# A graph layer whose rows are gathered by index: seven tiles per turn from lane tables in place of five, and the gather's indices loaded turn by turn

## The chip, the core and the metric

One core of a Trainium2 chip. The metric is the device time of one execution in microseconds; the median of three runs of the kernel before is 3563.18 us (3562.52 to 3563.67).

## What is computed

```
h   = relu(layernorm(x))                      # 12500 nodes x 64
msg = gelu(concat(h[src], edge) @ W1 + b1)    # 400000 edges, 16 edge features
msg = msg @ W2 + b2
agg = segment_sum(msg, dst)                   # dst is sorted, src is random
u   = concat(h, agg) @ W3 + b3
out = x + h + gelu(layernorm(u) * ln_scale + ln_bias)
```

All in float32. The largest part of the data is `h[src]`: 400000 rows of 64 floats, picked at random from a table of 12500. The kernel keeps `table = h @ W1[0:64]` in HBM, so that a fetched row only needs the product of the edge's features added to it before the gelu. W2 is applied after the sum over the edges, to the 12500 sums.

## The kernel before

**Chunks and tiles.** The edges are cut into 625 chunks of T = 5 tiles of 128 edges. For each chunk:

- its rows are brought into `rows[:, k, :]` (128 x 320), one of five slots k in a ring, or slot 5 for a dense chunk;
- PE makes the edge product (`edge_part`, `super_edge_part`, line 944) in PSUM;
- DVE adds it to the rows (the *argument*, `argument`, line 1223, and `part_argument`, line 1241);
- ACT takes the gelu (the *message*, `message`, line 778) and then copies five index columns into `idx` for the chunk that will use the slot next (line 781);
- DVE has made a one-hot of the destinations (`one_hot`, line 1245), and PE multiplies messages by it (`windows`, line 988);
- DVE adds the result to the running sums (`add_window`, line 1259), behind `move` (line 1251).

**How rows come.** There are three ways:

1. *Gather.* POOL issues one indirect DMA per tile (`gather`, line 653): 128 rows of 256 bytes. It waits until the indices of the slot are ready.
2. *Lane tables* (a *dense tile*). The table stands in SBUF as `lanes`, split into a high and a low part, as 128 partitions x A1 = 14 nodes x G = 7. For a tile, DVE makes a one-hot of 128 x 14 x 128 in two halves (`lane_one_hot`, line 1305, one *lane one-hot* per half), PE runs a *burst* of 14 matmuls of 448 columns for each half (`burst`, line 1018), and DVE *picks* the right one of the seven from PSUM with a mask and a reduction (`pick`, lines 1323 and 1328).
3. *Single rows and columns.* For one tile per turn SP and ACT issue 128 small DMAs, one row each (`fetch_rows`, lines 505 and 738), and for one more tile ACT copies 128 columns of a transposed table (line 742); PE folds these into the edge product (line 956). SP does its part in seven *batches* of 16 rows, ACT in nine.

**Turns.** Ten rounds of six chunks come first (they also build the lane tables), then 14 chunks one by one, then 50 *turns* of 11 chunks, and one last chunk. In a turn the chunks at places p = 0, 1, 3, ..., 10 are gathered (steps d = 0 to 9), and the chunk at p = 2 (`TURN`) is dense: three of its tiles come from the lane tables, one from the single rows, one from the columns. Two more dense tiles fill the last tile of the gathered steps `SPARE` = 1 and `SPARE2` = 9, so that POOL gathers four tiles there and five elsewhere: 48 per turn. So five dense tiles per turn, ten bursts, one to each step: while turn s runs, the tiles of turn s + 1's dense chunk are made.

**Order.** All five engines run orders written out by hand, and wait for each other by semaphores. DVE issues the argument of chunk c + 1 within chunk c, ahead of the addition of chunk c. In a chunk PE does the edge product of the next chunk, then the burst, then the windows. POOL starts a slot when the message of five steps before has been read. SP's queue in a turn: half of the edge features (line 458) at p = 0 and at p = 6; the parity row at p = 1; the side edges at p = 2 (line 411); a batch of rows at each of p = 3 to 9 (line 505); the lanes' keys in two parts (`next_key`, line 474), of four tiles and one.

The indices of all gathered chunks are loaded once, at the start (`src_all`, 1410 KB).

## Time and profile before

| | us |
|---|---|
| median of three runs | 3563.18 |
| profiled execution | 3564.47 |
| its span (first to last instruction) | 3562.7 |
| PE busy | 2741.0 |
| POOL busy | 2640.2 |
| DVE busy | 1744.8 |
| ACT busy | 1708.7 |

The mean granted clock of TensorE in it is 0.882 of full speed. "Busy" counts instructions from start to end; issuing DMAs on SP and ACT is not counted. The page's chain follows the work that ended last back to what released it. A timeline row gives the start, the length, the engine, the line, and in brackets how long the engine had been idle and what ended that.

### The profile page before, as it was taken

The numbers are of one execution on the slowest core, as the hardware profiler recorded it, in microseconds if no ns is written. First come the engines' busy times: TensorE is split into PE (matmuls) and PEld (weight loads), VectorE is DVE, ScalarE is ACT, GpSimd is POOL, SyncE is SP. The second block draws the span as 40 slices with busy tenths as digits, with TensorE's granted clock in tenths as the row PEclk, the third lists the DMA queues.
The fourth block names the chain that finished last, engine by engine and source line by source line (L and its number), as shares of the span: only waits on it lengthen the run. The fifth ranks groups of instructions, "written<-read, shape, count | busy, mean of one in ns | idle before, by whom it ended". The sixth has DMA issues, their size and how long they took to land.

```text
span 3562.7 us, 88095 instructions
## 1 busy us (share of the span) xinstructions
PE 2741.0 (77%) x15345; PEld 2214.0 (62%) x15346; DVE 1744.8 (49%) x3766; ACT 1708.7 (48%) x7694; POOL 2640.2 (74%) x2795
## 2 busy tenths in 40 slices
PE   2556677878887878787888887878887887888786
PEld 2344466666666666666666666666666666666666
DVE  5532344545455445454545454455454545455455
ACT  3221245555555455555554545455545554545532
POOL 7777777777777777777777777777777777777771
PEclk8655699999899999999999999899999999989895
DMA  7233312121212121112121212112221122221113
GB/s 211 64 71 85 67 39 44 39 44 39 42 40 42 40 43 40 42 39 43 38 41 40 42 41 42 40 42 40 41 41 42 40 42 40 42 41 41 41 36 75
DMA packets 207472, 174.70 MB, mean 49 GB/s; under 512 B 79527, under 2 KB 149161, under 8 KB 207046
## 3 DMA queue, kind: packets, MB, share of 16 engines
q0 software_dynamic: 89360, 94.15, 14.7%
q1 hardware_dynamic: 116365, 79.82, 8.3%
q10 hardware_dynamic: 1702, 0.24, 0.0%
q8 instruction: 16, 0.26, 0.0%
q14 instruction: 29, 0.24, 0.0%
HBM read 157.71 MB, written 16.25 MB: 49 GB/s over the span
## 4 chain that ended last, share of the span: by engine, by line
POOL 54%; issue 22%; PE 6%; ACT 6%; ACTq 4%; DMA 3%; DVE 2%; DVEq 2%; POOLq 1%; SPq 0%
POOL rows L653 53%; ACT cols L742 4%; PE psum L1018 3%; DMA rows<-table,idx 3%; ACTq L377 2%; POOL table_T L642 2%; ACTq L738 1%; PE psum L1093 1%; ACT msg L778 1%; PE psum L988 1%; DVEq L1265 1%; ACTq L742 1%; ACT idx L781 1%; DVE rows L1223 0%; DVEq L1262 0%
## 5 line engine op out<-in xcount | busy, mean ns | idle before, releaser
L653 POOL DMA_INDIRECT rows<-table,idx x2720 | 2577.0, 947 | 829.4 <-issue 811.4
L1018 PE MATMUL psum<-lanes,lane_hot 128*128 128x448 f32 x7140 | 1764.9, 402 | 23.4 <-issue 23.1
L742 ACT ACTIVATE cols<-table_T,parity 128x1 f32 x6400 | 1235.9, 280 | 879.2 <-issue 879.2
L1018 PEld LDWEIGHTS psum<-lanes,lane_hot 128*128 128x128 f32 x7140 | 1445.2, 207 | 292.2 <-issue 110.6
L988 PE MATMUL psum<-hot,msg 128*65 128x64 f32 x6250 | 534.3, 237 | 595.0 <-DVE hot L1245 567.8
L988 PEld LDWEIGHTS psum<-hot,msg 128*65 128x65 f32 x6250 | 470.4, 149 | 803.8 <-DVE hot L1245 769.5
L1223 DVE TENSOR_TENSOR rows<-rows,psum 128x320 f32<-128x320 f32 x464 | 223.4, 481 | 798.3 <-DMA rows<-table,idx 789.0
L1245 DVE TENSOR_TENSOR hot<-dst_all,psum 128x320 f32<-128x320 f32 x625 | 304.8, 488 | 588.6 <-issue 588.5
L1305 DVE TENSOR_TENSOR lane_hot<-key,psum 128x896 fp32r<-128x896 int32 x510 | 550.8, 1080 | 0.0
L778 ACT ACTIVATE msg<-rows 128x320 f32<-128x320 f32 x564 | 262.4, 465 | 601.1 <-DVE rows L1223 558.0
L944 PE MATMUL psum<-w_edge,edge 81*128 81x320 f32 x1000 | 398.5, 481 | 31.2 <-issue 30.7
L1259 DVE TENSOR_TENSOR sums_all<-sums_all,psum 65x64 f32 x625 | 135.8, 217 | 174.4 <-PE psum L988 162.2
L944 PEld LDWEIGHTS psum<-w_edge,edge 81*128 81x128 f32 x1000 | 156.5, 197 | 37.7 <-issue 37.4
L1251 DVE TENSOR_TENSOR dst_all<-dst_all,psum 128x5 f32 (+1 forms) x625 | 99.2, 159 | 142.0 <-issue 138.4
L1328 DVE TENSOR_REDUCE rows<-picked 128x64 f32<-128x448 f32 x255 | 158.1, 620 | 8.7
L1323 DVE TENSOR_TENSOR picked<-psum,mask 128x448 f32<-128x448 f32 x255 | 157.4, 617 | 0.0
L781 ACT COPY idx<-src_all 128x5 int32 (+1 forms) x564 | 110.5, 196 | 69.5
L939 PE MATMUL psum<-w_edge,edge 81*128 81x320 f32 x128 | 77.5, 704 | 15.1 <-issue 15.1
L785 ACT ACTIVATE msg<-rows 128x320 f32<-128x320 f32 x51 | 24.0, 471 | 131.7 <-DVE rows L1339 131.7
L642 POOL DMA_INDIRECT table_T<-in_x,side_all x50 | 55.2, 1104 | 15.1 <-issue 15.1
L1241 DVE TENSOR_TENSOR rows<-rows,psum 128x320 f32<-128x320 f32 x100 | 48.8, 488 | 28.8 <-DMA rows<-table,idx 17.3
L956 PEld LDWEIGHTS psum<-fold,cols 128*128 128x128 f32 x100 | 20.2, 252 | 61.5 <-ACT cols L742 61.5
(140 smaller groups left out, 674.4 us busy)
## 6 DMA issues: line engine op xcount, KB each, us to landing
rows<-table SPq DMA_DIRECT2D x5600, 0.2 KB
rows<-table,idx POOLq DMA_INDIRECT x2720, 2.5
edge<-in_edge_t SPq DMA_DIRECT2D x100, 200.0 KB
key<-key_dram SPq DMA_DIRECT2D x51, 256.0 KB
rows<-table ACTq DMA_DIRECT2D x800, 0.2 KB
key<-key_dram SPq DMA_DIRECT2D x51, 64.0 KB, 3.3
parity<-parity_dram SPq DMA_DIRECT2D x100, 32.0 KB
table_T<-table SPq DMA_DIRECT2D x7, 448.0 KB, 4.4
```

The source lines that it names most:

```text
L653: nc.gpsimd.indirect_dma_start(out=rows[:, k, t * H:(t + 1) * H], out_offset=None, in_=table[0:N, :], in_offset=bass.IndirectOffsetOnAxis( ...
L742: one = nc.scalar.activation(cols[:, e:e + 1], table_T[:, bass.ds(node, 1)], ACT.Copy, scale=parity[:, e:e + 1])
L778: nc.scalar.activation(msg[:, at, :, 0:H], rows[:, k, :].rearrange("p (t h) -> p t h", h=H), ACT.Gelu_apprx_tanh).then_inc(msg_ready, 1)
L781: nc.scalar.copy(idx[:, k, :], src_all[:, bass.ds((n + SLOTS) * T, T)]).then_inc(idx_ready, 1)
L944: nc.tensor.matmul(ps_edge[at][:, 0:T * H], edge[:, (d + SLOTS) % STEPS, :], w_edge[:], start=True, stop=True).then_inc(u_ready, 1)
L988: last = nc.tensor.matmul(ps_seg[0:H + 1, 0:W], msg[:, at, t, :], hot[:, t, :], start=(t == 0), stop=(t == T - 1))
L1018: last = nc.tensor.matmul(ps_dense[t][:, 0:G * H], lane_hot[half][:, a - lo, :], lanes[:, a, piece, :], start=(a == 0 and piece == 0), sto ...
L1223: nc.vector.tensor_tensor(rows[:, k, :], rows[:, k, :], ps_edge[at][:, 0:T * H], ALU.add).then_inc(z_ready, 1)
L1245: nc.vector.tensor_tensor(hot[:], rel_c.rearrange("p (t a) -> p t a", a=1).broadcast_to([P, T, W]), iota_t, ALU.is_equal).then_inc(hot_rea ...
L1305: nc.vector.tensor_tensor(lane_hot[half][:], key[:, t * P:(t + 1) * P].rearrange("p (a e) -> p a e", a=1).broadcast_to([P, hi - lo, P]), p ...
L1323: nc.vector.tensor_tensor(picked_v, ps_dense[t][:, 0:G * H].rearrange("p (h a) -> p h a", a=G), mask[:, t, :].rearrange("p (h a) -> p h a" ...
L1328: nc.vector.tensor_reduce(rows[:, k, to * H:(to + 1) * H], picked_v, AX.X, ALU.add).then_inc(dense_ready, 1)
```

## The change

- Seven dense tiles per turn (`TD` = 7) in place of five. Three go to the dense chunk as before, four to the last tile of steps 0, 1, 2 and 8 (`FAR_TARGETS`; those of steps 2 and 8 are for the running turn, those of 0 and 1 for the next). POOL gathers 46 tiles per turn.
- 14 bursts and 14 lane one-hots per turn. Which bursts a place gets is a table: places 3, 6 and 9 get two, the dense chunk at place 2 now gets one, and the others one. In the last turn there are ten, since the last chunk needs five tiles.
- A lane one-hot whose half is still being read by a burst of the same chunk is made late, behind `move` (`turn_hots`, with `late`).
- The gathers of the turns take their indices from `turn_idx`, which SP loads by half a turn (`load_idx`), behind a wait for the argument of the last chunk that used the half. POOL waits for that load at steps 0 and 5 and for the message of five steps before at each. ACT's index copies in the turns go away; `src_first` (160 KB) holds only the indices of the chunks before the turns.
- The key of a turn is seven tiles, loaded in parts of four and three.

```
+TD = 7
+BURSTS = [[0], [1], [2], [3, 4], [5], [6], [7, 8], [9], [10], [11, 12], [13]]
+LAST_BURSTS = [[0], [1], [2], [3], [4], [5], [6], [7], [8], [9], []]
+LAST_PICKS = {3: 0, 4: 1, 6: 2, 8: 3, 10: 4}
+BANKS = [5, 6, 7, 5, 6, 7, 6]
+FAR_TARGETS = {0: (1, 2), 4: (1, 8), 5: (0, 0), 6: (0, 1)}
+SPARED = {d: (t, ahead) for t, (ahead, d) in FAR_TARGETS.items()}
...
+            def load_idx(s, half):
+                n = super_main(s, half * SLOTS)
+                sp.dma_start(turn_idx[:, half * SLOTS:(half + 1) * SLOTS, :].rearrange("p d t -> p (d t)"),
+                             src_t[:, bass.ds(n * T, SLOTS * T)]).then_inc(idx_landed[half], 16)
...
                     if d == 0:
                         sp.wait_ge(u_ready, super_chunk(s, 0))
                         load_half(s, 1)
+                        if idle_half:
+                            sp.wait_ge(z_ready, super_main(s - 1, STEPS - 1) + 1)
+                            load_idx(s, 1)
                     if d == SLOTS and not last:
                         sp.wait_ge(u_ready, super_chunk(s, p))
                         load_half(s + 1, 0)
+                        sp.wait_ge(z_ready, super_main(s, SLOTS - 1) + 1)
+                        load_idx(s + 1, 0)
...
+            def turn_gather(s, d, tiles, landed):
+                if d % SLOTS == 0:
+                    pool.wait_ge(idx_landed[d // SLOTS], 16 * s + 16)
+                before = (s, place_of(d - SLOTS)) if d >= SLOTS else (s - 1, place_of(d + SLOTS))
+                pool.wait_ge(msg_ready, super_chunk(*before) + 1)
+                fetch(ring(MAIN0 + d), tiles, turn_idx[:, d, :], landed)
...
+                if refill:
+                    act.wait_ge(msg_ready, c + 1)
+                    nc.scalar.copy(idx[:, k, :], src_first[:, bass.ds((n + SLOTS) * T, T)]).then_inc(idx_ready, 1)
...
-                    if d is not None:
-                        burst(s + 1, d)
+                    for h in (LAST_BURSTS if last else BURSTS)[p]:
+                        burst(s + 1, h)
...
+            def turn_hots(s, p, late, last=False, end=False):
+                now = (LAST_BURSTS if last else BURSTS)[p] if p >= 0 else []
+                if p == SUPER - 1:
+                    following = [] if end else [(s + 2, h) for h in BURSTS[0]]
+                else:
+                    following = [(s + 1, h) for h in (LAST_BURSTS if last else BURSTS)[p + 1]]
+                for b, h in following:
+                    if ((h - 2) % HB in now) == late:
+                        lane_one_hot(b, h)
```

On PE, the instructions of the chunk at place 3 of a turn, before (`lanes` and `lane_hot` are a burst, `edge` the edge product, `msg` the windows; register and branch instructions stand between them):

```order
L944 MATMUL psum<-w_edge,edge 128x320
L980 ISA
L980 TENSOR_LOAD first_tab
L980 ISA x2
L1013 REGISTER_ALU
L371 REGISTER_ALU
L1018 MATMUL psum<-lanes,lane_hot 128x448 x14
L983 UNCONDITIONAL_BRANCH
L985 REGISTER_ALU
L988 MATMUL psum<-hot,msg 65x64 x5
```

And in the change:

```order
L998 MATMUL psum<-w_edge,edge 128x320
L1034 ISA
L1034 TENSOR_LOAD first_tab
L1034 ISA x2
L1067 REGISTER_ALU
L1074 MATMUL psum<-lanes,lane_hot 128x448 x14
L1067 REGISTER_ALU
L381 REGISTER_ALU
L1074 MATMUL psum<-lanes,lane_hot 128x448 x14
L1037 UNCONDITIONAL_BRANCH
L1039 REGISTER_ALU
L1042 MATMUL psum<-hot,msg 65x64 x5
```

A second burst stands between the edge product and the windows; at places 6 and 9 it is the same.

On DVE, the end of the dense chunk (place 2), before, from the argument of the next chunk to the addition into the sums:

```order
L1223 TENSOR_TENSOR rows<-rows,psum 128x320
L1262 REGISTER_ALU
L1262 TENSOR_LOAD base_tab
L1262 ISA x2
L1250 REGISTER_ALU
L1251 TENSOR_TENSOR dst_all<-dst_all,psum 128x5
L1259 ISA
L1259 TENSOR_TENSOR sums_all<-sums_all,psum 65x64
```

And in the change, at the same place:

```order
L1296 TENSOR_TENSOR rows<-rows,psum 128x320
L1317 REGISTER_ALU
L1317 TENSOR_LOAD base_tab
L1317 ISA x2
L1305 REGISTER_ALU
L1306 TENSOR_TENSOR dst_all<-dst_all,psum 128x5
L381 REGISTER_ALU
L1360 TENSOR_TENSOR lane_hot<-key,psum 128x896
L1314 ISA
L1314 TENSOR_TENSOR sums_all<-sums_all,psum 65x64
```

A late lane one-hot stands between the move and the addition, behind a wait for this chunk's burst; another lane one-hot and a pick now stand ahead of the argument in this chunk, where none were.

On SP, the queue at place 6 of a turn in the change, behind three batches of rows:

```order
L489 DMA edge<-in_edge_t 80x5x128
L494 ISA
L494 DMA turn_idx<-in_src_t 128x25
L516 ISA
L510 ISA
L510 DMA key<-key_dram 128x512
L387 TENSOR_LOAD sp_list
L542 DMA rows<-table 1x256 x16
```

The index load and the first key part stand in a row there, ahead of the fourth batch; before, the key part stood two batches later, and there was no index load.

## Rows read from the trace of the kernel before

**Rows 1.** Page: busy us of each engine, share of the span, instructions

```profile
PE 2741.0 (77%) x15345; PEld 2214.0 (62%) x15346; DVE 1744.8 (49%) x3766; ACT 1708.7 (48%) x7694; POOL 2640.2 (74%) x2795
```

**Rows 2.** Page: the chain that ended last, shares of the span by line

```profile
POOL rows L653 53%; ACT cols L742 4%; PE psum L1018 3%; DMA rows<-table,idx 3%; ACTq L377 2%; POOL table_T L642 2%; ACTq L738 1%; PE psum L1093 1%; ACT msg L778 1%; PE psum L988 1%; DVEq L1265 1%; ACTq L742 1%; ACT idx L781 1%; DVE rows L12
```

**Rows 3.** Page: groups; count, then busy us, mean ns, idle us before them

```profile
L653 POOL DMA_INDIRECT rows<-table,idx x2720 | 2577.0, 947 | 829.4 <-issue 811.4
...
L642 POOL DMA_INDIRECT table_T<-in_x,side_all x50 | 55.2, 1104 | 15.1 <-issue 15.1
```

**Rows 4.** Line 653 alone, whole span: ns, first and last start

```profile
L653 POOL DMA_INDIRECT rows<-table,idx x2720: 940/944/4244, 75.1 to 3480.3; - x195
...
DMA to landing us min/median/max: 2.3/2.5/4.4
```

**Rows 5.** Timeline of POOL: start us, length, idle before

```profile
2007.00 0.94 POOL L653 DMA_INDIRECT rows<-table,idx  x1 [0.30 <-issue]
...
2066.91 0.94 POOL L653 DMA_INDIRECT rows<-table,idx  x1 [0.30 <-issue]
```

**Rows 6.** Waits between 1000 and 3000 us: total us, times, longest

```profile
DVE rows L1223 <- DMA rows<-table,idx: 454.2, 201, 4.3
```

**Rows 7.** Timeline of PE

```profile
2006.00 0.75 PE L988 MATMUL psum<-hot,msg 128*65 128x64 f32 x10
...
2006.94 3.25 PE L1018 MATMUL psum<-lanes,lane_hot 128*128 128x448 f32 x14
2010.03 0.75 PE L988 MATMUL psum<-hot,msg 128*65 128x64 f32 x10
...
2022.03 0.81 PE L988 MATMUL psum<-hot,msg 128*65 128x64 f32 x10 [1.93 <-DVE hot L1245]
...
2023.28 4.58 PE L1018 MATMUL psum<-lanes,lane_hot 128*128 128x448 f32 x14
...
2057.08 0.62 PE L956 MATMUL psum<-fold,cols 128*128 128x64 f32 x2
```

**Rows 8.** Timeline of DVE

```profile
2002.76 0.22 DVE L1259 TENSOR_TENSOR sums_all<-sums_all,psum 65x64 f32 x1
2003.81 0.49 DVE L1245 TENSOR_TENSOR hot<-dst_all,psum 128x320 f32<-128x320 f32 x1 [0.84 <-issue]
2004.22 1.08 DVE L1305 TENSOR_TENSOR lane_hot<-key,psum 128x896 fp32r<-128x896 int32 x1
2005.22 0.62 DVE L1323 TENSOR_TENSOR picked<-psum,mask 128x448 f32<-128x448 f32 x1
...
2006.45 0.11 DVE L1470 MEMSET rows<- 128x64 f32 x1
2007.09 0.49 DVE L1223 TENSOR_TENSOR rows<-rows,psum 128x320 f32<-128x320 f32 x1 [0.53 <-DMA rows<-table,idx]
...
2008.17 0.22 DVE L1259 TENSOR_TENSOR sums_all<-sums_all,psum 65x64 f32 x1
...
2054.21 0.49 DVE L1245 TENSOR_TENSOR hot<-dst_all,psum 128x320 f32<-128x320 f32 x1 [2.43 <-issue]
```

**Rows 9.** Timeline of ACT

```profile
2007.97 0.46 ACT L778 ACTIVATE msg<-rows 128x320 f32<-128x320 f32 x1
2008.56 0.19 ACT L781 COPY idx<-src_all 128x5 int32 x1
...
2010.71 2.71 ACT L742 ACTIVATE cols<-table_T,parity 128x1 f32 x14 [1.96 <-issue]
```

**Rows 10.** Timeline of SP's queue

```profile
2062.73 18.18 SPq L505 DMA_DIRECT2D rows<-table  x48
2081.18 0.34 SPq L458 DMA_DIRECT2D edge<-in_edge_t  x1
```

**Rows 11.** Busy time by stretch: PE, PEld, DVE, ACT, POOL, then granted clock

```profile
1000.00:3000.00 2000.00, 1612.36 (x9136) 1306.86 (x9135) 1001.97 (x2200) 1048.96 (x4982) 1511.48 (x1603) 0.93 0.20 41
```

**Rows 12.** DMA issues by line: count, KB each, us to landing

```profile
dst_all<-in_dst_t SPq DMA_DIRECT2D x1, 1562.5 KB, 12.3
src_all<-in_src_t SPq DMA_DIRECT2D x1, 1410.0 KB, 10.3
```

More of the change, by code:

```diff
@@ L551, in _ @@
                 mixed_round(i, 2)
[L552 removed]
+            mixed_round(BUILDS - 1, LAST_BUILD)
             sp.wait_ge(far_ready, 2)
@@ L648, in _, with fetch @@
             pool.wait_ge(table_stored, 16 * 2 * NB)
-            def gather(n, k, tiles, landed):
-                pool.wait_ge(idx_ready, n + 1)
+            def fetch(k, tiles, found, landed):
                 pool.nop(nofuse=True)
@@ L667, in super_round @@
                     k = ring(MAIN0 + d)
[L668 to L671 removed]
+                    if spared(d, last):
+                        turn_gather(s, d, T - 1, part_landed[d])
                     else:
[L673 removed]
+                        turn_gather(s, d, T, rows_landed[k])
             with pool.Fori(0, S - 1) as s:
@@ L1008, in q_part, with burst @@
                 last.then_inc(q_out, 1)
-            def burst(b, d):
-                t, half = d // 2, d % 2
+            def burst(b, h):
+                t, half = h // 2, h % 2
                 lo, hi = HALVES[half]
-                pe.wait_ge(lane_hot_ready, b * STEPS + d + 1)
+                pe.wait_ge(lane_hot_ready, b * HB + h + 1)
                 if half == 0:
-                    wait_for(pe, picked_ready, b * T + (-2, -1, 1, 2, 0)[t])
+                    earlier = [u for u in range(t) if BANKS[u] == BANKS[t]]
+                    again = [u for u in range(TD) if BANKS[u] == BANKS[t]]
+                    wait_for(pe, picked_ready, b * TD + (earlier[-1] + 1 if earlier else again[-1] + 1 - TD))
                 for a in range(lo, hi):
@@ L1545, with tile_of @@
     src_c = src.reshape(chunks, T * P)
-    side_c, own = src_c[side].copy(), src_c[side[RAW:]]
-    for tile, first, count in ((T - 1, RAW * (SLOTS + 1) + pre + SPARE, dense - 1),
-                               (T - 2, RAW * (SLOTS + 1) + pre - 1, dense - 1)):
-        spare = [first + b * (2 * SLOTS + 1) for b in range(count)]
-        side_c[RAW:-1, tile * P:(tile + 1) * P] = src_c[spare][:, (T - 1) * P:T * P]
+    raw_c, own = src_c[side[:RAW]], src_c[side[RAW:]]
+    turn0 = RAW * (SLOTS + 1) + pre
+    turn = 2 * SLOTS + 1
+    last_of = src_c[:, (T - 1) * P:T * P]
+    def tile_of(b, t):
+        if t not in FAR_TARGETS:
+            return own[b, (t - 1) * P:t * P]
+        ahead, d = FAR_TARGETS[t]
+        return last_of[turn0 + (b - ahead) * turn + d + (d >= TURN)]
+    lists = [np.concatenate([tile_of(b, t) for t in range(TD)]) for b in range(dense - 1)]
+    lists.append(np.concatenate([own[dense - 1], own[dense - 1, 0:(TD - T) * P]]))
+    lists = np.stack(lists)
     rows_of, cols_of = own[:, (T - 1) * P:T * P], own[:, (T - 2) * P:(T - 1) * P]
```

221 lines of the change are left out of this document (122 added, 99 removed).

## The prediction

> **What bounds the kernel now.** I read the page first, then the chain that ended last, then one turn (the 11 chunks that the loop of 50 repeats) engine by engine. Two engines are busy for three quarters of the span, PE 2741 us and POOL 2640 us [rows 1]. Busy shares don't tell which one decides. The chain does: its largest share is POOL's gather line, with "issue", the pause behind each gather, next [rows 2]. The gather line stands 2720 times, 2577.0 us busy, and of its 829.4 us of idle time 811.4 us are "issue" [rows 3]. From its first start at 75.1 us to its last at 3480.3 us [rows 4], POOL does nothing else. In the steady turns a gather starts every 1.25 us, and 48 of them take 59.91 us (2007.00 to 2066.91) [rows 5]: a turn. So POOL never waits for its readers. The other side agrees: between 1000 and 3000 us DVE stood 454.2 us before the argument of a chunk until rows landed [rows 6]. Rows land 2.5 us after their gather, 4.4 us at worst [rows 4], and DVE takes them at once, so only about one of the five row slots is in use, and some four chunks of slack (about 20 us) lie between POOL and its readers.
>
> The rate of the whole is thus the number of gathers times 1.2485 us (59.93 us over 48), until another engine needs as long per turn.
>
> **The gathers.** Two more tiles per turn come from the lane tables: 46 gathers a turn in place of 48, one fewer ahead of the loop, and in the last turn 48 in place of 49. That is 2720 - 1 - 49 x 2 - 1 = 2620. Saved on the path: 100 x 1.2485 = **124.9 us**, if POOL stays the bound at 46 x 1.2485 = **57.43 us a turn**. Everything else in the change matters only through that "if".
>
> **PE, a turn.** Where PE runs without a pause, the windows start at 2006.00, the burst at 2006.94, behind the edge product, and the next windows at 2010.03 [rows 7]: 3.09 us for a burst of 14 matmuls and 0.94 us for the rest of a chunk. The dense chunk's fold adds 0.62 us [rows 7], I take 0.7 with the step to it. Now: 10 x 3.09 + 11 x 0.94 + 0.7 = 41.9 us. After: 14 x 3.09 + 10.3 + 0.7 = **54.3 us** of 57.43. The fourteen bursts stand one to a chunk, two in chunks 3, 6 and 9 (7.1 us each). The 12.4 us that are added lie in time in which PE now waits, but only 3.1 us of reserve are left. In chunks 0 to 3 PE needs 4.0 + 4.7 + 4.0 + 7.1 = 19.9 us, while POOL delivers them in 3 x 4 x 1.2485 = 15.0 us; that lag of 5 us is well inside the slack of 20 us, and in chunks 4 to 10 POOL needs 42.4 us against PE's 34.4.
>
> **DVE, a turn.** A chunk with a pick: addition into the sums at 2002.76, one-hot at 2003.81, lane one-hot at 2004.22, pick at 2005.22, argument at 2007.09 (behind a memset of 0.11 and a wait of 0.53), addition at 2008.17 [rows 8]. So a chunk costs 1.05 + 0.41 + 1.08 = 2.5 us, a lane one-hot 1.0, a pick 1.2, and the loop's end 1.6 more (an idle time of 2.43 before the one-hot where 0.84 is usual [rows 8]). After: 11 x 2.5 + 14 x 1.0 + 7 x 1.2 + 1.6 = **51.5 us**; before 45.1.
>
> **ACT, a turn.** A chunk with a batch of columns runs from its message at 2007.97 to the end of the columns at 2013.42 [rows 9]: 5.45 us. The index copy in it ends at 2008.75, 0.32 us after the message, and goes away; 5.15 us stay. Nine such chunks and two bare messages: **47.4 us**.
>
> **SP and the index loads.** Per turn SP gets two more issues (0.34 us, as the edge halves [rows 10]), each behind a wait for an argument that is one chunk old. Queued behind them are the key parts and the batches of rows; seven batches at 18.18 / 3 = 6.1 us make 42.4 us of SP's 57.4, so there is room. The critical one is the load for the next turn's step 0: SP comes to it behind three batches, at 2081.2 where those start at 2062.7 [rows 10]. POOL ends step 3 about 3 us after 2062.7 (a turn earlier DVE got step 3's rows at 2007.09 [rows 8], so its last gather began at 2004.5, and a turn is 59.9 us), and steps 4 to 9 are 29 gathers, 36 us. Of these 39 us the batches take 18.5 and the landing 2.5: I cost the loads at nothing, with a cover of 18 us. If that were gone, POOL would stand before step 0 with all later gathers behind it. Key part 1 grows from 64 to 192 KB and may hold rows up by a microsecond once a turn: inside the slack.
>
> **Start and end.** The index load ahead of everything shrinks from 1410 to 160 KB. [...] The load that shrinks is one of several large ones in that time [rows 12], so I take 0.7 of it, between 0 and 8. In the last chunk the burst goes and the pick stays: between 0 and the burst's 3.1 us, I take 1, since there DVE stands on the path. For the lane one-hots that follow a burst in the same chunk and for the turns where the lag comes with late rows, between 0 and 1 us a turn, so 0 to 50 us; I take 2 us in all, since the reserves above are positive on each engine.
>
> **Sum.** The profiled execution took 3564.5 us: 3564.5 - 124.9 - 0.7 - 1 + 2 = 3439.9. The median of the runs is 1.3 us below that execution, so **3439 us**.
>
> **Rival 1: the readers bind at 58.5 us a turn.** The reserves hold only while the engines overlap freely. They hang on each other: the windows need the message, the message the argument, the argument the addition of the chunk before last. ACT can be ahead of PE by about one chunk, not by three. Taking chunks 3 to 0 in three groups of a double and two singles, a group costs PE 7.1 + 2 x 4.0 = 15.2 us and ACT 3 x 5.15 = 15.5 us. Then 3 x 15.5 + 1.6 for the loop's end + 4.7 for chunk 1 with the fold + 5.7 for chunk 2, where DVE has two lane one-hots and a pick, makes 58.5. Against it: the last two chunks leave ACT idle, which it can use to catch up. Time: 3439 + 50 x 1.07 = **3492 us**, between 3450 and 3545.
>
> **Rival 2: slower, TensorE's clock.** The granted clock is 0.93 on average between 1000 and 3000 us [rows 11], and it has two levels: the burst at 2006.94 took 3.25 us, the one at 2023.28, behind 1.9 us of idle time, 4.58 us [rows 7]. [...] If the share of the lower level stayed, PE would need 54.3 / 0.93 = 58.4 us, above POOL, and the time would be about 3488. [...] Against it: the low stretches follow PE's waits for rows, and a PE that lags doesn't wait. [...]
>
> **Rival 3: it does not do what it says.** The index loads come late, or the waits in front of them hold up SP. More than 18 us of delay in SP's queue, and another 2.5 us that POOL then stands, give the gain back: **3560 us**.
>
> **Chances.** POOL stays the bound, 3439 (3432 to 3450): 0.64. Rival 1: 0.22, two thirds of it below 3500. Rival 2: 0.09, slower. Rival 3: 0.05, half of it within 0.2% of the old time (7 us, about what a measurement of this kernel can tell from no change). The range from 3432 to 3500 holds 0.64 + 0.15, near 8 in 10. Faster: 0.64 + 0.22 + 0.02 = 0.88; same 0.03; slower 0.09.
>
> **What would show it.** Right: 2620 gathers, still 1.25 us apart, idle time before them all "issue"; a turn of 57.4 us; PE busy near 95% at a granted clock above 0.93; DVE's wait for rows shrunk but still there. Rival 1: POOL idle before gathers on ACT's messages, with a granted clock near 1. Rival 2: the same idle time with a clock below 0.93. Rival 3: POOL waits for the index DMA. The forecast is wrong if POOL's idle time over "issue" is above some 20 us in sum.

## The result, and the profile after

The changed kernel takes **3521.81 us** (median of 4 runs, 3520.99 to 3522.17) beside 3562.85 us for the kernel before in the same measurement (3562.16 to 3563.67): a ratio of 0.9884, 95% interval 0.9867 to 0.9902. It is 41 us faster, a third of the 124 us forecast, and outside the range. The first rows, to set beside [rows 1 to 3], are of the page of the changed kernel: busy times, instruction queue, chain by engine, gathers of the turns.

```profile
PE 3089.2 (88%) x18145; PEld 2715.1 (77%) x18146; DVE 2034.7 (58%) x4166; ACT 1607.0 (46%) x7189; POOL 2545.0 (72%) x2694
...
q14 instruction: 271, 2.22, 0.2%
...
PE 68%; issue 11%; POOL 10%; DVE 6%; DVEq 4%; DMA 1%; ACT 0%; POOLq 0%; ACTq 0%; SPq 0%
...
L696 POOL DMA_INDIRECT rows<-table,turn_idx x2302 | 2172.4, 944 | 781.1 <-issue 666.7
```

The chain has moved from POOL to PE. The gather line by itself (its source view):

```profile
L696 POOL DMA_INDIRECT rows<-table,turn_idx x2302: 938/944/961, 481.8 to 3434.0; - x192
L696 POOL DMA_INDIRECT rows<-table,idx x318: 940/944/4047, 73.8 to 480.5; - x159
...
  issue: 762.7, 2488
  DMA turn_idx<-in_src_t: 90.6, 51
  ACT msg L831: 23.8, 78
  ACT idx L835: 1.3, 3
```

There are 2302 + 318 = 2620 gathers, as forecast. But POOL now stands 115.7 us for something else than "issue", where the prediction put its limit at 20. That the index DMA is named is a trap: the load is issued behind a wait for an argument, and the argument was late. (In e14 below, with the same loads, this wait is gone.) Who was late? The longest waits between 1000 and 3000 us (total, times, longest):

```profile
DVE hot L1300 <- issue: 413.9, 303, 6.5
...
DVE sums_all L1314 <- PE psum L1042: 271.9, 133, 2.5
...
PE psum L1042 <- DVE hot L1300: 124.0, 33, 4.3
POOL rows L696 <- DMA turn_idx<-in_src_t: 75.9, 39, 3.6
```

PE's wait for the one-hot comes 33 times in 2000 us, once a turn, 3.8 us each; [rows 6], DVE's wait for rows, is gone. Here is the place, first on DVE, then on PE (start, length, engine, line, and the idle time before):

```profile
2031.81 0.21 DVE L1314 TENSOR_TENSOR sums_all<-sums_all,psum 65x64 f32 x1
2037.95 0.49 DVE L1300 TENSOR_TENSOR hot<-dst_all,psum 128x320 f32<-128x320 f32 x1 [5.93 <-issue]
```

```profile
2031.56 3.20 PE L1074 MATMUL psum<-lanes,lane_hot 128*128 128x448 f32 x14
2038.50 1.24 PE L1042 MATMUL psum<-hot,msg 128*65 128x64 f32 x10 [3.74 <-DVE hot L1300]
2039.54 1.38 PE L1007 MATMUL psum<-w_edge,edge 81*128 81x320 f32 x2
2040.71 0.53 PE L1010 MATMUL psum<-fold,cols 128*128 128x64 f32 x2
2041.00 3.59 PE L1074 MATMUL psum<-lanes,lane_hot 128*128 128x448 f32 x14
2044.43 0.75 PE L1042 MATMUL psum<-hot,msg 128*65 128x64 f32 x10
```

At the end of its loop DVE stands 5.93 us where it stood 2.43 us before [rows 8]; VectorE's loop of 49 turns branches back 48 times, and all 48 pauses are between 5.8 and 6.5 us, in the kernel before between 2.40 and 2.45. (Behind the last turn of the loop, where it does not branch back, the changed kernel's pause is 2.15 us.) PE stands 3.74 us for it, and for the next microseconds its granted clock is 0.50 in place of 1.00 (2038.7 to 2042.0): windows 1.24 us in place of 0.75, edge product 1.38 in place of 0.76, burst 3.59 in place of 3.25. PE's own work of 54.3 us, as forecast, 3.8 us of waiting and these 1.4 us make 59.5 us; a turn takes 59.3 us. The instruction queue says what the pause is. On the page of the kernel before that row is

```profile
q14 instruction: 29, 0.24, 0.0%
```

The change has 271 packets, 2.22 MB, so 8.2 KB each, 242 more. Here is the queue in the change's turn from the branch at 2032.2 us to the one at 2091.5, then in the first 3.5 us of it (`--dma` with these windows):

```profile
q14 instruction: 5, 0.04, 0.3%
```

```profile
q14 instruction: 2, 0.02, 2.2%
```

In the kernel before, from the branch at 2051.6 us to the next, the queue moves nothing. The packet records have the same for all 48 turns behind a branch back: 5 in the change (two more in one of the turns), 0 before. VectorE's loop body went from 375 to 393 instructions, and its code is brought in anew in each turn: e3, e5 and e14 below have 270, 180 and 32 packets by the place and the form of the loop alone. The records of VectorE's sequencer (`DVEq`) show where in the pause it stands. Here are the branch at the loop's end and the first instruction behind it, at the turn end above (the numbers behind the colon are the length in ns, then the start in us):

```profile
L1558 DVEq COMPARE_BRANCH  x1: 66/66/66, 2032.2 to 2032.2; - x1
L1558 DVEq FUSED_REGOPS  x1: 85/85/85, 2035.7 to 2035.7; - x1
```

And in the kernel before, at the turn end of [rows 8]:

```profile
L1486 DVEq COMPARE_BRANCH  x1: 66/66/66, 2051.6 to 2051.6; - x1
L1486 DVEq FUSED_REGOPS  x1: 85/85/85, 2051.9 to 2051.9; - x1
```

The sequencer stands 3.4 us between the two in the change and 0.24 us before (medians over the loop ends), and in all 48 turns of the change two of the five packets land in that time. The rest of the pause, 2.27 us in both, is the three table loads that follow.

### The profile page after: what moved, and what is told of

The parts are those of the page before. It is cut to its first block, busy times and chain, and to the rows that moved or that the text cites. A ratio compares the mean times of both kernels' runs of the same rounds, so it can differ in the third digit from the quotient of the medians.

```text
span 3520.0 us, 93958 instructions
## 1 busy us (share of the span) xinstructions
PE 3089.2 (88%) x18145; PEld 2715.1 (77%) x18146; DVE 2034.7 (58%) x4166; ACT 1607.0 (46%) x7189; POOL 2545.0 (72%) x2694
## 3 DMA queue, kind: packets, MB, share of 16 engines
q14 instruction: 271, 2.22, 0.2%
## 4 chain that ended last, share of the span: by engine, by line
PE 68%; issue 11%; POOL 10%; DVE 6%; DVEq 4%; DMA 1%; ACT 0%; POOLq 0%; ACTq 0%; SPq 0%
PE psum L1074 49%; PE psum L1042 9%; POOL rows L696 8%; PE psum L998 7%; DVEq L1320 2%; DVE lane_hot L1360 2%; PE psum L1007 2%; POOL table_T L686 1%; PE psum L1150 1%; DVE rows L1382 1%; DVE hot L1300 1%; DVEq L1317 1%; DVE picked L1377 1%; DVEq L1323 1%; PE psum L1010 0%
## 5 line engine op out<-in xcount | busy, mean ns | idle before, releaser
L696 POOL DMA_INDIRECT rows<-table,turn_idx x2302 | 2172.4, 944 | 781.1 <-issue 666.7
L1074 PE MATMUL psum<-lanes,lane_hot 128*128 128x448 f32 x9940 | 2308.1, 386 | 5.9 <-DVE lane_hot L1360 5.4
L1074 PEld LDWEIGHTS psum<-lanes,lane_hot 128*128 128x128 f32 x9940 | 1920.9, 194 | 242.6 <-DVE lane_hot L1360 7.6
L1042 PEld LDWEIGHTS psum<-hot,msg 128*65 128x65 f32 x6250 | 495.3, 149 | 387.4 <-DVE hot L1300 334.0
L1360 DVE TENSOR_TENSOR lane_hot<-key,psum 128x896 fp32r<-128x896 int32 x710 | 769.3, 1084 | 32.5 <-PE psum L1074 32.5
L1042 PE MATMUL psum<-hot,msg 128*65 128x64 f32 x6250 | 517.2, 235 | 283.7 <-DVE hot L1300 275.9
L696 POOL DMA_INDIRECT rows<-table,idx x318 | 310.6, 977 | 97.3 <-issue 96.0
L998 PE MATMUL psum<-w_edge,edge 81*128 81x320 f32 x1000 | 378.9, 460 | 0.0
L1382 DVE TENSOR_REDUCE rows<-picked 128x64 f32<-128x448 f32 x355 | 220.1, 620 | 12.1
L1377 DVE TENSOR_TENSOR picked<-psum,mask 128x448 f32<-128x448 f32 x355 | 219.3, 618 | 0.0
L993 PE MATMUL psum<-w_edge,edge 81*128 81x320 f32 x128 | 72.6, 665 | 15.4 <-issue 15.2
L1007 PE MATMUL psum<-w_edge,edge 81*128 81x320 f32 x100 | 64.5, 745 | 0.0
```

What stands on the lines that cost most here:

```text
L696: nc.gpsimd.indirect_dma_start(out=rows[:, k, t * H:(t + 1) * H], out_offset=None, in_=table[0:N, :], in_offset=bass.IndirectOffsetOnAxis( ...
L998: nc.tensor.matmul(ps_edge[at][:, 0:T * H], edge[:, (d + SLOTS) % STEPS, :], w_edge[:], start=True, stop=True).then_inc(u_ready, 1)
L1007: nc.tensor.matmul(ps_edge[at][:, 0:T * H], edge[:, SIDE_EDGE, :], w_edge[:], start=True, stop=False, skip_group_check=True)
L1042: last = nc.tensor.matmul(ps_seg[0:H + 1, 0:W], msg[:, at, t, :], hot[:, t, :], start=(t == 0), stop=(t == T - 1))
L1074: last = nc.tensor.matmul(ps_dense[t][:, 0:G * H], lane_hot[half][:, a - lo, :], lanes[:, a, piece, :], start=(a == 0 and piece == 0), sto ...
L1360: nc.vector.tensor_tensor(lane_hot[half][:], key[:, t * P:(t + 1) * P].rearrange("p (a e) -> p a e", a=1).broadcast_to([P, hi - lo, P]), p ...
```

## The experiments

Two theories. **A**: the fetch of VectorE's code at each loop end (it lengthens the pause from 2.4 to 5.9 us) exceeds the 3.1 us of reserve that PE has; without it POOL is the bound again. **B**: Rival 1, the readers bind by their lockstep wherever the pause lies. In the expectations "after" is the changed kernel. "Place" is the number of the body's first instruction in VectorE's program as the kernel writes it out, ahead of compilation, and of the first one behind it. All runs:

| run | body, place | packets q14 | pause, us | turn, us | time, us | ratio to before |
|---|---|---|---|---|---|---|
| before | 375, 1172 to 1547 | 29 | 2.42 | 59.90 | 3562.85 | 1 |
| changed | 393, 1186 to 1579 | 271 | 5.92 | 59.29 | 3521.81 | 0.9884 [0.9867, 0.9902] |
| e1 shift 160 | 393, 1346 to 1739 | 274 | 4.91 | 58.22 | 3470.85 | 0.9726 [0.9709, 0.9742] |
| e2 shift 40 | 393, 1226 to 1619 | 272 | 5.00 | 57.97 | 3455.53 | 0.9682 [0.9663, 0.9702] |
| e3 before, shift 60 | 375, 1232 to 1607 | 270 | 5.5 | 60.0 | 3568.64 | 1.0000 [0.9990, 1.0010] |
| e4 half a burst | 393, 1186 to 1579 | 271 | 6.05 | 57.53 | 3454.46 | one run |
| e5 seven turns a loop | 2709 | 180 | 2.26 | 57.43 | 3448.26 | 0.9679 [0.9663, 0.9695] |
| e6 shorter body | 371, 1107 to 1478 | 270 | 4.74 | 58.0 | 3456.68 | 0.9702 [0.9686, 0.9718] |
| e7 the same, shift 67 | 371, 1174 to 1545 | 31 | 2.36 | 57.43 | 3448.03 | 0.9677 [0.9660, 0.9693] |
| e8 before, new indices | 375, 1172 to 1547 | 31 | 2.42 | 59.91 | 3562.65 | 1.0001 [0.9992, 1.0011] |
| e9 e7 + 2.5 us | 372, held | 31 | 4.62 | 57.37 | 3448.84 | 0.9681 [0.9665, 0.9697] |
| e10 e7 + 3.5 us | 372, held | 31 | 5.49 | 58.5 | 3487.36 | 0.9790 [0.9773, 0.9806] |
| e11 shorter, shift 85 | 371, 1192 to 1563 | 31 | 2.36 | 57.41 | 3449.56 | 0.9684 [0.9667, 0.9700] |
| e12 shift 235 | 393, 1421 to 1814 | 273 | 7.98 | 61.35 | 3620.66 | 1.0161 [1.0144, 1.0178] |
| e13 shift 107 | 393, 1293 to 1686 | 272 | 8.01 | 61.31 | 3622.02 | 1.0165 [1.0148, 1.0182] |
| e14 shift 114 | 393, 1300 to 1693 | 32 | 2.67 | 57.41 | 3447.52 | 0.9676 [0.9660, 0.9692] |
| e15 e14, late loads | 393, 1300 to 1693 | 32 | 2.67 | 57.41 | 3441.95 | 0.9662 [0.9649, 0.9675] |

The kernel before took 3568.6 us beside e1 to e4 and 3562.5 to 3563.5 us beside the others. The pause is the median over the turns, from the last addition to the next one-hot; in e9 and e10 it holds the filler. A turn is the distance of two such one-hots, as a mean from the first to the last turn.

### e1, e2, e3: only the place of the code is moved

```
             dve.wait_ge(raw_landed, 16 * T * RAW)
+            for n in range(160):                       # e2: 40, e3: 60 in the kernel before
+                nc.vector.memset(pad[0:1, n:n + 1], 0.0)
```

> The changed kernel with 160 more DVE instructions (memsets of one number each) far ahead of the turns, where DVE waits for the first gathers anyway; the code of the turns is the same, it only lies 160 instructions later. Theory A, the place of the code: DVE's pause at the end of each turn went from 2.4 us before to 5.9 us in the change because the loop's body (393 instructions, 375 before) now lies across one more block of fetched code; shifted by 160 it lies in one block fewer, the pause falls back to 2.4 us, PE's wait of 3.7 us there goes, and the time falls to between 3437 and 3465 us (POOL the bound at 57.4 us a turn). [...] Theory B, the length of the body or something that DVE waits for at the end of a turn: the pause stays at 5.9 us and the time at 3522 us. Theory C, the readers bind without the pause: the pause falls and the time stays above 3490 us.

> The same with 40 instructions in place of 160: the body still lies across as many blocks as in the change. Theory A: pause 5.9 us, time 3522 us, as the change. If the memsets themselves or any shift did it, this one would fall too, or be slower by the memsets' time (a few us).

> The kernel before with 60 such instructions, which by theory A moves the end of its body over the edge of a block. Theory A: the pause at the end of a turn rises from 2.4 to 5.9 us although nothing in the turns changes; the time stays within 5 us of 3563, since POOL is the bound and PE has 18 us to spare in a turn. Theory B: pause 2.4 us.

e3 is a hit. Moving the code alone takes the kernel before from 29 to 270 packets and its pause from 2.42 to 5.5 us, at an unchanged time: POOL is the bound, with slack in its rows. So the fetch goes with the place of the code, not with what the turn does. e1 and e2 are misses in their size: the code is still fetched, but the pause is 4.9 or 5.0 us, and with 1 us less of it the time falls by 51 and 66 us (56 and 72 us by the ratios). That a shift by 160 takes the body into one block fewer rested on a size of block that no run shows; the blocks that the runs do show stand under e11 to e14. That already speaks against B. The pause is not all, though: e1 has the shorter one of the two and takes 15 us more; this stays open.

### e4: PE relieved, the pause left

```
-                    for piece in range(PIECES):
+                    for piece in range(1):
```

> The changed kernel with half of each burst: the matmuls with the low part of the lane tables are left out, so PE needs about 54.3 - 21.6 = 32.7 us a turn. Theory A with PE as the one full engine: the pause stays at 5.9 us, but PE has the time for it, POOL is the bound and the time is 3437 to 3450 us. Theory C, the readers hold each other up through ACT and DVE (58.5 us a turn): the time stays at 3480 us or above.

This leaves the low part of the table out of each burst (half its matmuls). Waits between 1000 and 3000 us:

```profile
POOL rows L696 <- issue: 480.7, 1575, 0.3
...
DVE hot L1300 <- issue: 367.5, 278, 6.3
...
DVE rows L1280 <- DMA rows<-table,turn_idx: 256.0, 103, 3.9
```

POOL's waits for others are down to 7.4 us in sum, and DVE waits for rows again, with a pause of 6.05 us. It takes both, a full PE and the pause, to displace POOL.

### e5, e6, e7, e8: the loop end made rare, the body made short, the index part alone

```
-            with dve.Fori(0, S - 1) as s:
-                super_round(s)
+            with dve.Fori(0, (S - 1) // 7) as q:       # e5
+                for j in range(7):
+                    super_round(q * 7 + j)
```

```
             def load_base(c):                          # e6
-                return dve.value_load(base_tab[0:1, bass.ds(c, 1)], min_val=0, max_val=N - 1)
+                return table_value(base_tab[0:1, bass.ds(c, 1)], 0, N - 1)
```

`table_value` is the same load without the assertion behind it, which is two register instructions. e7 is e6 with 67 of the memsets. e8 is the kernel before with `turn_idx`, `load_idx` and `turn_gather` of the change, and five lane tiles.

> The changed kernel with VectorE's loop of 49 turns written as 7 rounds of 7 turns each; the same instructions in the same order, only VectorE's loop end comes 7 times in place of 49. Theory A (VectorE's code is fetched anew at each loop end, pause 5.9 us, and TensorE waits 3.7 us for it each turn, POOL has nothing to do with it): the pause is gone in 42 of 49 turns, the turn falls from 59.36 to the 57.43 us that POOL needs for 46 gathers, or stays up to 0.4 us above it, since TensorE's 54.3 us leave reserve; 3522 - 42 x 1.9 = 3440 us, up to 3460; the instruction queue moves about as much or more code, since the whole of it runs through once. Theory B (the readers bind through their lockstep, the loop end only shows where the wait is taken): the wait of TensorE moves to another place of the turn, time 3500 us or more. [...]

> The changed kernel without the bounds assertions on VectorE's loads of a window's base: two register instructions fewer per load, so the loop's body is 371 instructions in place of 393 (the kernel before: 375, with a pause of 2.4 us at the loop's end), and begins 79 instructions earlier. Theory A1 (only the length counts; 375 is held, 393 is not): pause back at 2.4 us, some 30 packets on the instruction queue, turn 57.4 to 57.8 us, 3440 to 3460 us. Theory A2 (the place counts as well: the body must lie within three blocks of 128 instructions; the kernel before, at 1172 to 1547, does so only if the blocks begin 108 to 117 places off, and then this body, at 1107 to 1478, does not): pause stays at 4.9 to 5.9 us, 270 packets, time 3455 to 3525 us as in the two shifted kernels. Theory B (lockstep): 3522 us either way, less the 0.05 us per chunk of the two instructions.

> The same as the one before (body of 371 instructions), with 67 memsets of one number ahead of the loops, so that the body lies at 1174 to 1545, almost where the kernel before has its own (1172 to 1547). Theory A2 (length and place): pause 2.4 us, some 30 packets on the instruction queue, turn 57.4 to 57.8 us, time 3440 to 3460 us. Theory A1 (length alone) expects the same here, and the same in the run before. Theory B: 3522 us. If the pause is still near 5 us, both rules of place and length are wrong, and a body of 371 is no cure.

> The kernel before with the other half of the change alone: five lane tiles per turn and 48 gathers as before, but the gathers of the turns take their indices from the buffer that SP loads by half a turn, ACT's index copies in the turns are gone, the load ahead of everything is 160 KB. VectorE's body stays at 375 instructions, at the same place. POOL is the bound with 48 x 1.2485 us a turn, ACT has idle time, SP's loads come 18 us early: within 0.2% of the kernel before (3556 to 3571 us beside 3563), first gather at most 1 us earlier; the prediction's terms for this part were 0 and -0.7 us. A rival (the index loads or the waits ahead of them hold up SP or POOL): POOL idle on the index load by more than 10 us in sum and the time above 3571 us.

e5 at one of its six branches back (seven rounds of seven turns), and at a turn's end without one (DVE's timeline):

```profile
891.24 0.22 DVE L1314 TENSOR_TENSOR sums_all<-sums_all,psum 65x64 f32 x1
897.38 0.49 DVE L1300 TENSOR_TENSOR hot<-dst_all,psum 128x320 f32<-128x320 f32 x1 [5.93 <-issue]
...
950.13 0.21 DVE L1314 TENSOR_TENSOR sums_all<-sums_all,psum 65x64 f32 x1
952.68 0.49 DVE L1300 TENSOR_TENSOR hot<-dst_all,psum 128x320 f32<-128x320 f32 x1 [2.33 <-issue]
```

Straight code costs no pause of that size, although all of it is brought in (180 packets in all, 149 more than e7, whose code is held). And 2.3 us are left where there is no loop end: they belong to the three table loads with which a turn begins. A held loop end costs 0.4 us more (2.67 in e14, below, which has the same instructions), a fetched one 3.6. e7's pause of 2.36 us has a held loop end in it too, but its three loads take 1.98 us in place of 2.27, since the assertions are gone. A and A2 hit in e5, e6 and e7: turn 57.43 us in e5 and e7, and the same 371 instructions are fetched at 1107 and held at 1174. B expected 3500 us or more and is out. Length counts as well as place: 371 instructions at 1192 (e11, below) are held, 393 at 1186 are not. e8 shows the other half of the change to be worth nothing by itself, in either direction, as it was costed.

### e9, e10: the pause without the fetch

```
+                    if p == 0 and not last:
+                        nc.vector.tensor_reduce(pad[0:1, 0:1], lanes[0:1, 0:5, 0, 0:448].bitcast(F32), AX.XY, ALU.max)
                     one_hot(rel_c)
```

(e10 has `0:8` and `0:404`.)

> The kernel of the run before last (body of 371 instructions at 1174, code held, turn 57.44 us, 3448 us) with one reduction on VectorE of 5 x 448 numbers in one partition ahead of the first one-hot of each turn: about 2.5 us (a reduction of 448 takes 0.62 us, one of 1280 1.48 us, both in the trace), so that the one-hot begins 2.36 + 2.5 = 4.9 us late, with the code still held. Theory P (only the length of the pause counts, whatever makes it): about 2.8 us of waiting on TensorE once a turn, turn 58.0 us, 3450 to 3462 us, as with a fetched body and a pause of 4.74 us (58.05 us, 3457 us); some 31 packets on the instruction queue. Theory F (the fetch itself costs, by its DMA traffic or by later stalls): turn 57.44 us, 3448 us.

> The same with a reduction of 8 x 404 numbers, about 3.6 us, so that the one-hot begins 2.36 + 3.6 = 5.95 us late, as in the changed kernel (5.93 us). Theory P: TensorE waits about 3.7 us once a turn, its clock is low behind it, turn 59.4 us, 3515 to 3530 us, with the code held (31 packets). Theory F: 3448 to 3465 us. If this comes out well below 3515 us while the run before is at 3455 us, part of the changed kernel's loss is not the pause.

Both expectations were wrong in size. The fillers made 4.62 and 5.49 us, not 4.9 and 5.95. At 4.62 us nothing is lost (3448.8 us beside 3448.0 in e7); at 5.49 us 38.5 us are, with the code held. Theory F in its pure form is out. By the times, a microsecond of pause costs a turn about one: 38.5 / 49 / 0.87 = 0.9 us from e9 to e10, (3620.7 - 3521.8) / 49 / 2.06 = 1.0 from the changed kernel to e12. From e10 the changed kernel's 0.43 us more would then cost 21 us, and 34.4 are there; and e6, with 0.12 us more pause than e9, takes 7.8 us longer. So a fetched pause seems somewhat dearer than a bare one of its length, by 2 to 13 us in sum. What that is stays open. One candidate is in the sequencer's records: in the changed kernel it stands 0.3 and 0.4 us longer than in e14 at two more places of every turn, both at the start of a new block of code by the count below (0.43 us ahead of 1223 and 0.44 ahead of 1350, where e14 has 0.14 and 0.03 at the same instructions). Also, e10 has no assertions, and the changed kernel has.

### e11 to e14: which code is held

> The body of 371 instructions again, shifted by 85 instead of 67 memsets, to 1192 to 1563. Theory A2 (the body must lie within three blocks of 128 instructions, which for 371 leaves 14 starting places of 128, and the held bodies at 1172 and 1174 put this one outside): fetched at each loop end again, 270 packets, pause 4.7 to 6 us, 3455 to 3525 us. A looser rule (a window of starting places wide enough for it, say 60 or more of 128): held, pause 2.4 us, 31 packets, 3448 us.

> The changed kernel as it is (body of 393 instructions), with 235 memsets of one number ahead of the loops: body at 1421 to 1814, which is 256 instructions behind 1165 to 1558. The bodies held so far lie at 1172 to 1547, 1174 to 1545 and 1192 to 1563, those fetched anew at 1107 to 1478, 1232 to 1607, 1186 to 1579, 1226 to 1619 and 1346 to 1739. Rule W (a window with a fixed beginning, somewhere from 1108 to 1172, and a fixed end, somewhere from 1563 to 1578, which repeats every 256 or 128 instructions): this body lies in it, so it is held: pause 2.3 to 2.4 us, 31 packets, turn 57.4 us, 3448 us, from 3522. Rule L (393 instructions are too many wherever they lie): pause 4.9 to 6 us, 270 packets, 3455 to 3522 us.

> The same with 107 memsets: body at 1293 to 1686, which is 128 instructions behind 1165 to 1558. Rule W with a period of 128 instructions: held, pause 2.3 to 2.4 us, 31 packets, 3448 us. Rule W with a period of 256: fetched anew, 270 packets, pause 4.9 to 6 us, 3455 to 3522 us. Rule L: fetched anew as well.

> The changed kernel as it is (393 instructions) with 114 memsets: body at 1300 to 1693, which is 128 behind 1172 to 1565. In the two runs before, bodies at 1293 and 1421 (both 128 or 256 behind 1165) had the same pause, 8.0 us, so the place counts by 128. What is held so far lies, by that count, at 1172 to 1547, 1174 to 1545 and 1192 to 1563; 1165 to 1558 is not. Rule W2 (a window of places that begins at 1166 to 1172 and ends at 1564 to 1578): this body is held if the window's end is at 1565 or behind (pause 2.3 us, 31 packets, 3448 us), else it is fetched anew with a pause near 5.9 us, as at 1186 (3500 to 3530 us); far from the 8 us of a body that begins 7 places earlier, since its first instruction lies in the same block as the ones behind it. If the pause is 8 us again, the block's edge does not lie between 1165 and 1172.

e11 missed A2, and e12 and e13 missed rule W by far: the changed kernel, its instructions the same, is 1.6% **slower** than the kernel before when its loop lies at 1421 or 1293. DVE and then PE in e12:

```profile
2019.81 0.21 DVE L1317 TENSOR_TENSOR sums_all<-sums_all,psum 65x64 f32 x1
2027.83 0.49 DVE L1303 TENSOR_TENSOR hot<-dst_all,psum 128x320 f32<-128x320 f32 x1 [7.81 <-issue]
```

```profile
2028.37 1.36 PE L1043 MATMUL psum<-hot,msg 128*65 128x64 f32 x10 [5.61 <-DVE hot L1303]
...
2030.98 4.14 PE L1075 MATMUL psum<-lanes,lane_hot 128*128 128x448 f32 x14
```

But the two agree to 0.04 us in their pause, 128 places apart; and in e14, seven places on, the same code is held. Why 8.0 us? In e12 the sequencer stands twice. The branch at the loop's end and the first instruction behind it, then that turn's first table load and the instruction behind it:

```profile
L1561 DVEq COMPARE_BRANCH  x1: 66/66/66, 2019.9 to 2019.9; - x1
L1561 DVEq FUSED_REGOPS  x1: 85/85/85, 2022.6 to 2022.6; - x1
...
L1326 DVEq TENSOR_LOAD <-first_tab x1: 306/306/306, 2022.8 to 2022.8; - x1
L1326 DVEq FUSED_REGOPS  x1: 190/190/190, 2026.0 to 2026.0; - x1
```

It stands 2.7 us behind the branch and 3.0 us again two instructions on: an edge between two blocks of code lies there. Both are brought in while VectorE waits: in each of the 48 turns one packet of `q14` begins and lands within the first stop and one within the second. The windows 2020.0 to 2022.6 and 2023.1 to 2026.0:

```profile
q14 instruction: 1, 0.01, 1.0%
```

```profile
q14 instruction: 1, 0.01, 0.7%
```

All placements then fit one rule. It was made from them; of e14's expectation only the place of the edge was at stake, since it left open whether the body would be held. For the rule the places are counted in VectorE's part of the compiled program, where a body of 393 instructions has 371, one of 375 has 353 and one of 371 has 349. The traces agree: from one branch back to the next they have 272 records of VectorE and its sequencer in the change, 254 before and 250 in e6, and each of the 11 branches at a chunk's end (line 1326 in the change) passes over 9 instructions more, 99 in all. With the records counted on from the body's first instruction, e12's second stop (median 2.97 us) is ahead of instruction 1344, and a smaller one, 0.41 us where e14 has 0.03, ahead of 1472, 128 further on. e13 has the same two ahead of 1216 (3.00 us) and 1344 (0.41), and e2 has one of 0.41 us ahead of 1344. e5 has stops of 0.40 to 0.41 us ahead of 1984, 2112 and 3392, which are 5, 6 and 16 times 128 behind 1344. With an edge every 128 instructions, at 960, 1088, 1216, 1344 and so on:

| runs | body as compiled | from the edge in front of it to its end | |
|---|---|---|---|
| e7 | 1095 to 1444 | 356 | held |
| e9, e10 | 1095 to 1445 | 357 | held |
| before, e8 | 1093 to 1446 | 358 | held |
| e11 | 1113 to 1462 | 374 | held |
| e14, e15 | 1221 to 1592 | 376 | held |
| the change, e4 | 1107 to 1478 | 390 | fetched |
| e6 | 1028 to 1377 | 417 | fetched |
| e3 | 1153 to 1506 | 418 | fetched |
| e1 | 1267 to 1638 | 422 | fetched |
| e2 | 1147 to 1518 | 430 | fetched |
| e13, e12 | 1214 to 1585, 1342 to 1713 | 497 | fetched, two stops |

All of it fits a body that is held if it lies within three blocks of 128 instructions, 384. (The runs place the limit between 376 and 390; that it is three whole blocks is the reading, not a measurement.) That is A2, which e11 seemed to refute only because its places were counted in the program as written out. The changed kernel ends 6 instructions behind its third block. In e12 and e13 the body begins two instructions ahead of an edge.

That a block has 128 instructions is read from four things: stops 128 instructions apart; a pause that repeats after 128 places (8.01 us in e13, 7.98 in e12); bodies of 371 to 375 that are held at 1172, 1174 and 1192 but fetched at 1107 and 1232; and the packets of e5, 22 from one branch back to the next, for 2555 instructions as compiled, where the change has 5 for 371. That is 17 more for 2184 more, one for 128.

POOL and DVE in e14 (source view of the gathers; DVE's timeline; the windows row of 1000 to 3000 us, with the granted clock third from the end):

```profile
  issue: 792.5, 2599
  ACT msg L832: 5.2, 17
```

```profile
2038.17 0.22 DVE L1317 TENSOR_TENSOR sums_all<-sums_all,psum 65x64 f32 x1 [0.37 <-PE psum L1043]
2041.06 0.49 DVE L1303 TENSOR_TENSOR hot<-dst_all,psum 128x320 f32<-128x320 f32 x1 [2.67 <-issue]
```

```profile
1000.00:3000.00 2000.00, 1896.57 (x11492) 1653.95 (x11493) 1253.02 (x2580) 1032.72 (x4835) 1511.61 (x1602) 1.00 0.21 44
```

This is the kernel that the prediction described: 2620 gathers, idle over "issue" but for 6.4 us, 57.41 us a turn, PE busy 95%, clock at its upper level.

### e15: the rest of the forecast

```
             sp.wait_ge(burst_done, HB * S + LAST_HB)
+            sp.wait_ge(z_ready, super_main(S - 1, STEPS - 1) + 1)
             for i in range(FB):
                 load_q(i)
```

> The kernel of the run before (the change with 114 memsets, body held, 3447.5 us) with one more wait on SP ahead of the ten loads for the end of the kernel: they begin behind the argument of the last gathered chunk. In the runs with a held body the wait for the last burst was over at 3354.4 us, before the last rows had landed, and those ten loads (3.0 MB) share the DMA engines with them: the last argument came 8.2 us after the last gather began (3361.66 or 3364.75 us), in the kernel before 2.4 us (3480.26 to 3482.64, its loads begin at 3483.01). Theory T (this collision is the rest that the forecast lacks): the last argument 2.4 us behind its gather, 5.8 us less: 3441 to 3443 us, the tail from the last gather to the end near 84 us in place of 91. Rival: the loads are then late for what follows and the time stays at 3447 us; or the rows land late for another reason.

In e14 the last argument comes 8.2 us behind the start of the last gather (3353.49), when its rows have landed; SP's ten loads for the end had begun at 3351.72. In e15 they begin at 3356.37, and the argument comes at 3355.80, 2.4 us behind its gather (3353.37). DVE, then SP, of e14:

```profile
3361.66 0.49 DVE L1283 TENSOR_TENSOR rows<-rows,psum 128x320 f32<-128x320 f32 x1 [9.86 <-DMA rows<-table,turn_idx]
```

```profile
3351.72 4.10 SPq L522 DMA_DIRECT2D region<-q_dram  x10
```

And of e15:

```profile
3355.80 0.49 DVE L1284 TENSOR_TENSOR rows<-rows,psum 128x320 f32<-128x320 f32 x1 [3.91 <-DMA rows<-table,turn_idx]
```

```profile
3356.37 3.68 SPq L522 DMA_DIRECT2D region<-q_dram  x10
```

3441.95 us (3440.78 to 3442.99, 5 runs), 5.6 us less than e14: a hit for T, and the best version here, 3.4% faster than the kernel before and 2.3% faster than the change.

## Why the prediction was wrong

- **The failed step is DVE's turn, in its term for the loop's end.** It took "1.6 us for the loop's end" from [rows 8] (2.43 less the usual 0.84) into the sum for after, as if it were a price of the branch and would stay. By the same reading it measured 5.9 - 0.8 = 5.1 us in the change. The 1.6 us were mostly the table loads' (e5), and the branch's own price hangs on whether the body is still held: it rose by 3.5 us with 18 instructions more at a place 14 further on. The prediction compared the instructions of a turn by kind and never counted the loop's body, though its length and place can be read from the program.
- **The second step that failed is the overlap: no row stood for the coupling.** DVE had 6 us of reserve in its own sum (51.5 of 57.4), and a pause of 5.9 us fits into that. What it doesn't fit into is PE's 3.1 us, since the windows of that chunk wait for the one-hot behind the pause. A reserve was taken engine by engine where the pause falls on one and is paid by another. The trace of the kernel before has a row of it, behind the one-hot of 2054.21 in [rows 8]: PE stands at the turn's end, and the windows behind it run at the lower clock (granted 0.50 from 2054 to 2060).

```profile
2054.75 1.36 PE L988 MATMUL psum<-hot,msg 128*65 128x64 f32 x10 [3.23 <-DVE hot L1245]
```

  The pause set against PE's 3.1 us would still have left only 5.9 - 2.4 - 3.1 = 0.4 us a turn to pay; the runs put the point from which PE loses between a pause of 4.6 and one of 5.5 us (e9, e10), and the clock adds to it. In the changed kernel PE's wait of 3.8 us and the 1.4 us of the clock exceed the 3.1 us by 2.1; the turn is 1.9 us above 57.4.
- **Gathers: right.** 2620; 46 of them take 57.4 us in e14, 1.248 us each, and there the last starts 126.8 us earlier than in [rows 4]. Forecast: 124.9 + 0.7.
- **PE: right.** 54.3 us a turn forecast; in e14 1896.57 us busy in 2000 / 57.41 = 34.8 turns, 54.4 us.
- **SP and the indices: right.** Nothing by e8. The 90.6 us of POOL's waiting on them in the changed kernel follow the readers' lateness; they are gone in e14.
- **Start: right** (first gather at 73.8 us in place of 75.1, and the 50 early gathers busy for 54.0 us in place of 55.2; 0.7 us were taken). No run shows where the 0.7 us, or a bound of 8 for them, come from: at 0.944 us each the 50 gathers would be busy for 47.2 us, they are for 54.0 even with the smaller load (53.8 in e8), and what lengthens them the traces do not tell. **Last chunk: wrong in sign.** "I take 1" as a gain, for the burst that goes. The wait for the last burst was also what held back the loads for the end; without a burst in the last chunk they collide with the last rows: 5.6 us lost, by e15. In the changed kernel itself this does not show: its last burst ends later, and the loads begin at 3437.73, behind the last argument (3437.03).
- **Rival 1: its marks appeared in part, its mechanism did not.** The time lies in its range, and POOL was idle. But of that only 23.8 us were on ACT's messages, its sign, and 90.6 on the index DMA, the sign of Rival 3; the granted clock was 0.96 between 1000 and 3000 us. So the signs alone would have pointed to the wrong rival. And the turn is 57.4 us with the pause gone (e5, e7, e14), so the lockstep does not bind at 58.5.
- **Rival 2: not the cause, but part of the price.** The clock stays up with the code held (1.00 between 1000 and 3000 us, [rows 11]: 0.93), so the unchanged share of 0.93, which gave PE 58.4 us, does not hold. Behind PE's wait of 3.74 us the clock falls to 0.50: about 0.5 + 0.6 + 0.3 us more for windows, edge product and burst, from the rows above. That the change could come out slower at all is right in e12, by another way than this rival's.
- **Rival 3: wrong**, by e8 and e14: the same index loads, and no gather waits for them.

## What to carry to other kernels

Before a change that lengthens a loop, count the body on every engine, as compiled, and look at the instruction queue's packets. Where they rose by 5.0 per iteration here, the code no longer stayed, and the loop end cost 3.5 us more that no line of the kernel shows. Where the loop's pause matters, give the engine several iterations of straight code per loop end (e5: 3448 us in place of 3522), or shorten the body (e7, 3448, but e6 3457); shifting it works too (e14), but any edit ahead of the loop can undo that, by 174 us here between e13 and e14. And price a pause against the reserve of the engine that waits for it, not of the one that has it; loads that start behind "the last X" move when X does.

## What the runs showed of the hardware

- The end of a loop on VectorE whose body is held cost about 0.4 us (e14's pause of 2.67 us against 2.26 in e5), 0.24 (the kernel before) to 0.27 us (e14) of it between the branch and the next instruction. With the body fetched, that gap was 2.7 us (e1) to 3.4 us (the change), and the whole pause 4.7 us (e6) to 8.0 us (e12, e13) in place of 2.4, nearly the same at places 128 apart (7.98 us in e12, 8.01 in e13).
- VectorE stood ahead of compiled instructions 128 apart: 1344 (2.97 us) and 1472 (0.41) in e12, 1216 (3.00) and 1344 (0.41) in e13. Counted from such an edge in front of them, bodies that end at most 376 instructions behind it were held (e14) and those that end 390 or more behind it were fetched (the change); 371 instructions were held in e14, and 349 fetched in e6. The bodies of e12 and e13, which begin two instructions ahead of an edge, stopped twice, for 2.8 and 3.0 us.
- The change brought in 5 packets of 8.2 KB in each turn behind a branch back (271 in all, 2.22 MB; 7 in one of the turns), for a body of 371 instructions as compiled; e5 brought in 22 for 2555. So a packet is 128 instructions, and the 5 are 640.
- In e5 2709 instructions of straight code (2555 as compiled) ran without a pause of microseconds for their own fetch (2.33 us at a turn's end without a branch back), while they were brought in. Stops of 0.3 to 0.4 us more than in e14 stand in it: 0.49 us from the start of a branch of line 1326 to the next instruction, at the start of a block, where e14 has 0.19.
- With 3.1 MB of loads begun 1.8 us before it (e14, 3351.72 and 3353.49), the last gather's rows were there 8.2 us after its start; with the loads behind them (e15), 2.4 us.
